# GpSimd's share of a split graph layer, dealt out two tiles at a time, and the residual sums moved between VectorE and GpSimd

## The diff under test

GpSimd's part of `a1` is now tiles 0 and 1 of five chunks (5, 8, 11, 14, 17) where it was tile 0 of ten. In the same five chunks VectorE makes two tiles of `a2` and GpSimd one; `TWO`, a list of six other chunks, goes away. The factor 0.9 is folded into the standard deviation of the normalisation. VectorE's sum with `large` now multiplies h0 by 0.1 itself; GpSimd no longer scales the base, and adds x to the finished `out_sb` in chunk 1 of the next block, after which the store starts. In the last block VectorE makes 0.1 h0 + x and adds `large` to it. The positions of the ten plain tiles and the chunks before which they are multiplied (`PLAIN_AHEAD`) are other ones; their number is the same. The part of block 0 that is done in fp32 ends at tile 43 instead of 44.

```diff
-PLAIN = (0, 4, 11, 18, 25, 32, 39, 43, 50, 54)
-PLAIN_AHEAD = (1, 1, 0, 1, 0, 1, 0, 1, 0, 1, 0, 1, 1, 0, 1, 1, 0, 0)
+PLAIN = (0, 4, 8, 15, 25, 32, 36, 46, 50, 57)
+PLAIN_AHEAD = (1, 1, 1, 0, 1, 0, 0, 1, 0, 1, 1, 0, 0, 1, 1, 0, 1, 0)
...
-POOLED = (3, 4, 6, 7, 9, 11, 12, 13, 15, 17)
-TWO = (4, 6, 10, 11, 15, 16)
+POOLED = (5, 8, 11, 14, 17)
...
-BASE_AT = (13, 15)
+XADD = 1
...
             def store(i):
-                sp.wait_ge(out_ready, i)
+                sp.wait_ge(out_summed, i)
...
             def leading_part(c):
-                nc.gpsimd.tensor_scalar(a1_sb[:, c % PARTS, 0:1, :], adj_of(c, 0, 1), BELOW, 1.0,
+                nc.gpsimd.tensor_scalar(a1_sb[:, c % PARTS, 0:2, :], adj_of(c, 0, 2), BELOW, 1.0,
                                         ALU.mult, ALU.mult).then_inc(a1_pool, 1)
...
-                n, t0 = chunk(i, c), 2 if c in TWO else 1
+                n, t0 = chunk(i, c), 2 if c in POOLED else 1
...
-                if c == base_at:
-                    nc.gpsimd.tensor_scalar(base_sb, base_sb, ALPHA, 1.0,
-                                            ALU.mult, ALU.mult).then_inc(base_scaled, 1)
-                if c == base_at + 1:
-                    pool.wait_ge(base_scaled, i + 1)
-                    nc.gpsimd.tensor_tensor(base_sb, base_sb, xrow_sb,
-                                            ALU.add).then_inc(base_summed, 1)
+                if c == XADD and not (isinstance(i, int) and i == 0):
+                    pool.wait_ge(base_loaded, i * 32)
+                    pool.wait_ge(out_ready, i)
+                    nc.gpsimd.tensor_tensor(out_sb, out_sb, xrow_sb, ALU.add).then_inc(out_summed, 1)
...
-                    if t == 0 and c in POOLED:
+                    if t == 1 and c in POOLED:
                         pe.wait_ge(a1_pool, pooled(i, c) + 1)
...
-                nc.scalar.activation(std[:, k0:k1], var[:, k0:k1], ACT.Sqrt).then_inc(std_ready, 1)
+                nc.scalar.activation(std[:, k0:k1], var[:, k0:k1], ACT.Sqrt,
+                                     scale=(1.0 - ALPHA) ** -2).then_inc(std_ready, 1)
...
-                t0 = 1 if c in POOLED else 0
+                t0 = 2 if c in POOLED else 0
                 nc.scalar.activation(a1_sb[:, c % PARTS, t0:WIDE, :], adj_of(c, t0), ACT.Copy,
...
             def add_large(i):
-                dve.wait_ge(base_summed, i)
+                dve.wait_ge(base_loaded, i * 32)
                 dve.wait_ge(d_used, chunk(i, 0))
-                nc.vector.scalar_tensor_tensor(base_sb, large[:, :], 1.0 - ALPHA, base_sb,
+                nc.vector.scalar_tensor_tensor(base_sb, base_sb, ALPHA, large[:, :],
                                                ALU.mult, ALU.add).then_inc(large_taken, 1)
...
+            def add_last():
+                dve.wait_ge(base_loaded, BLOCKS * 32)
+                nc.vector.scalar_tensor_tensor(base_sb, base_sb, ALPHA, xrow_sb,
+                                               ALU.mult, ALU.add).then_inc(base_summed, 1)
+                dve.wait_ge(base_summed, 1)
+                dve.wait_ge(d_used, chunk(BLOCKS, 0))
+                nc.vector.tensor_tensor(base_sb, large[:, :], base_sb, ALU.add).then_inc(large_taken, 1)
...
-                t1 = 2 if c in TWO else 1
+                t1 = 2 if c in POOLED else 1
                 nc.vector.tensor_tensor(a2_sb[:, c % SLOTS, 0:t1, :], adj_of(c, 0, t1),
                                         lead_of(c, 0, t1).bitcast(F32), ALU.subtract).then_inc(a2_dve, 1)
...
-            add_large(BLOCKS)
+            add_last()
             add_small(BLOCKS)
```

More of the change, by code:

```diff
@@ L42 @@
 FIRST = 12
-POOLED = (3, 4, 6, 7, 9, 11, 12, 13, 15, 17)
-TWO = (4, 6, 10, 11, 15, 16)
-EARLY_AT = (0, 6, 13, 20, 0, 6, 13, 19)
-EARLY_FREE = (0, 0, 0, 0, 2, 4, 6, 8)
+POOLED = (5, 8, 11, 14, 17)
+EARLY_AT = (0, 6, 12, 20, 0, 6, 13, 20)
+EARLY_FREE = (0, 0, 0, 0, 2, 6, 6, 8)
 EARLY = 27
-BASE_AT = (13, 15)
+XADD = 1
 SLOTS = 2
@@ L202, in gnn_layer @@
         d_used = sem("d_used")
-        base_scaled = sem("base_scaled")
         base_summed = sem("base_summed")
+        out_summed = sem("out_summed")
         large_taken = sem("large_taken")
@@ L262, in _ @@
                     load_block_unit(pair * 2 + 1, u, pair, 1)
-            store(BLOCKS)
+            sp.wait_ge(out_ready, BLOCKS)
+            sp.dma_start(out_t[BLOCKS - 1], out_sb).then_inc(stored, 16)
             sp.wait_ge(stored, 16 * (BLOCKS + 1))
@@ L279, in landed @@
             def landed(i, c):
-                u = first_tile(c) // TILES_U
-                pool.wait_ge(adj_loaded[u % RING], unit_landed(i, u))
+                u0, u1 = first_tile(c) // TILES_U, (first_tile(c) + 1) // TILES_U
+                pool.wait_ge(adj_loaded[u0 % RING], unit_landed(i, u0))
+                if u1 > u0:
+                    pool.wait_ge(adj_loaded[u1 % RING], unit_landed(i, u1))
             def leading_part(c):
-                nc.gpsimd.tensor_scalar(a1_sb[:, c % PARTS, 0:1, :], adj_of(c, 0, 1), BELOW, 1.0,
+                nc.gpsimd.tensor_scalar(a1_sb[:, c % PARTS, 0:2, :], adj_of(c, 0, 2), BELOW, 1.0,
                                         ALU.mult, ALU.mult).then_inc(a1_pool, 1)
             def trailing_parts(i, c):
-                n, t0 = chunk(i, c), 2 if c in TWO else 1
-                base_at = BASE_AT[isinstance(i, int) and i == 0]
+                n, t0 = chunk(i, c), 2 if c in POOLED else 1
                 if c + 1 in POOLED:
                     landed(i, c + 1)
-                if c == base_at:
-                    pool.wait_ge(base_loaded, i * 32 + 32)
                 pool.wait_ge(a1_ready, n + 1)
@@ L527, in inverse @@
                 dve.wait_ge(ln_step, n * STEPS + 4)
-                nc.vector.scalar_tensor_tensor(error[:, k0:k1], square[:, k0:k1], -0.5, var[:, k0:k1],
+                nc.vector.scalar_tensor_tensor(error[:, k0:k1], square[:, k0:k1], -0.5 * (1.0 - ALPHA) ** -2, var[:, k0:k1],
                                                ALU.mult, ALU.mult).then_inc(ln_step, 1)
@@ L565, in add_small @@
                 dve.wait_ge(stored, i * 16)
-                nc.vector.scalar_tensor_tensor(out_sb, small[:, :], (1.0 - ALPHA) * (HALF + 1.0), base_sb,
+                nc.vector.scalar_tensor_tensor(out_sb, small[:, :], HALF + 1.0, base_sb,
                                                ALU.mult, ALU.add).then_inc(out_ready, 1)
+            def add_last():
[5 more added lines that the diff above has]
+                nc.vector.tensor_tensor(base_sb, large[:, :], base_sb, ALU.add).then_inc(large_taken, 1)
             def trailing_parts(i, c, between=None):
```

## The computation

```python
# x: 8192 x 128, adj: 8192 x 8192, h0 = L0_gnn_h: 8192 x 128, all fp32
h   = jnp.maximum(_layernorm(x, axis=-1), 0.0)
out = x + (1.0 - 0.1) * (adj @ h) + 0.1 * h0
```

## The kernel as it stood

| what | value |
|---|---|
| median of 3 runs | 769.62 us |
| profiled execution: its time, its span | 769.74 us, 767.9 us |
| TensorE busy / granted clock | 757.9 us (99%) / 0.999 |
| VectorE, ScalarE, GpSimd busy | 738.8 (96%), 730.0 (95%), 691.6 us (90%) |
| one block, from line 566 at 394.61 us to line 566 at 440.93 us | 46.32 us |
| TensorE's share of the chain that ended last | 92% |
| DMA queue for adj, x, h0 | 95.5% of 16 engines' span |

### Profiler output for the unedited kernel

How to read it: one execution, slowest core, us unless ns; L and a number is a source line. 1 busy time by engine, 2 the same in 40 slices (tenths; PEclk the granted TensorE clock), 3 DMA queues, 4 the chain that set the end, 5 groups by cost and what they waited for, 6 DMA issues and landing times.

```text
span 767.9 us, 11722 instructions
## 1 busy us (share of the span) xinstructions
PE 757.9 (99%) x2968; PEld 548.8 (71%) x2968; DVE 738.8 (96%) x763; ACT 730.0 (95%) x634; POOL 691.6 (90%) x476
## 2 busy tenths in 40 slices
PE   8999999999999999999999999999999999999998
PEld 5546777777777777777777777777777777777775
DVE  6989999999999999999999999999999999999997
ACT  4899999999999999999999999999999999999995
POOL 0149999999999999999999999999999999999997
PEclk9999999999999999999999999999999999999999
DMA  8999999999999999999999999999999999999990
GB/s 356 419 417 379 374 381 354 402 382 380 371 357 404 369 388 392 365 394 364 384 390 373 371 365 402 373 379 383 366 384 384 399 370 362 395 353 402 387 377 14
DMA packets 45225, 285.33 MB, mean 372 GB/s; under 512 B 5152, under 2 KB 5152, under 8 KB 12448
## 3 DMA queue, kind: packets, MB, share of 16 engines
q1 hardware_dynamic: 45072, 285.23, 95.5%
q10 hardware_dynamic: 144, 0.00, 0.0%
HBM read 281.02 MB, written 4.19 MB: 371 GB/s over the span
## 4 chain that ended last, share of the span: by engine, by line
PE 92%; DVE 4%; DMA 1%; POOL 1%; issue 1%; SPq 0%; DVEq 0%; POOLq 0%
PE small L377 25%; PE large L358 25%; PE small L368 24%; PE large L351 17%; DMA room<-x_t 1%; DVE stats L492 1%; DVE e_sb L553 1%; DVE h_sb L548 1%; POOL a_sb L300 1%; POOL e_sb L277 0%; DVE square L523 0%; POOL a_sb L286 0%; DVE gap L500 0%; DVE var L511 0%; DVE error L528 0%
## 5 line engine op out<-in xcount | busy, mean ns | idle before, releaser
L300 POOL TENSOR_TENSOR a_sb<-adj_sb,a_sb 128x1024 fp32r<-128x1024 f32 (+1 forms) x276 | 558.3, 2040 | 12.3
L575 DVE SCALAR_TENSOR_TENSOR d_sb<-lead,adj_sb 128x1536 fp32r<-128x1536 f32 x276 | 482.9, 1750 | 1.3 <-PE large L358 0.4
L468 ACT ACTIVATE lead<-adj_sb 128x1536 fp32r<-128x1536 f32 x276 | 396.2, 1435 | 13.5 <-DVE a_sb L583 13.3
L473 ACT ACTIVATE a_sb<-adj_sb 128x1024 fp32r<-128x1024 f32 (+1 forms) x276 | 341.0, 1236 | 0.0
L358 PE MATMUL large<-d_sb,e_sb 128*128 128x512 f32 x828 | 297.8, 468 | 0.0
L377 PE MATMUL small<-a_sb,h_sb 128*128 128x512 f32 x828 | 236.9, 394 | 3.3 <-POOL a_sb L300 0.9
L583 DVE TENSOR_TENSOR a_sb<-adj_sb,lead 128x512 fp32r<-128x512 f32 (+1 forms) x276 | 235.6, 854 | 0.1
L368 PE MATMUL small<-a_sb,h_sb 128*128 128x512 f32 x828 | 234.0, 391 | 0.0
L358 PEld LDWEIGHTS large<-d_sb,e_sb 128*128 128x128 f32 x828 | 155.6, 188 | 96.5 <-issue 73.6
L377 PEld LDWEIGHTS small<-a_sb,h_sb 128*128 128x128 f32 x828 | 152.9, 188 | 46.6 <-issue 12.5
L368 PEld LDWEIGHTS small<-a_sb,h_sb 128*128 128x128 f32 x828 | 155.4, 188 | 34.7
(11 more groups left out here) (30 smaller groups left out, 96.9 us busy)
## 6 DMA issues: line engine op xcount, KB each, us to landing
adj_sb<-adj_t SPq DMA_DIRECT2D x256, 1024.0 KB, 7.3
room<-x_t SPq DMA_DIRECT2D x18, 256.0 KB, 6.9
room<-h_t SPq DMA_DIRECT2D x16, 256.0 KB, 6.2
out_t<-room SPq DMA_DIRECT2D x16, 256.0 KB, 6.7
room<-x_t SPq DMA_DIRECT2D x7, 512.0 KB, 13.4
touch<-adj_t ACTq DMA_DIRECT2D x1, 2.0 KB, 3.1
```

The lines of the kernel that those rows point to most:

```text
L300: nc.gpsimd.tensor_tensor(a2_sb[:, c % SLOTS, t0:WIDE, :], adj_of(c, t0), a1_sb[:, c % PARTS, t0:WIDE, :].bitcast(F32), ALU.subtract).then ...
L468: nc.scalar.activation(lead_of(c), adj_of(c), ACT.Copy, scale=BELOW).then_inc(lead_ready, 1)
L473: nc.scalar.activation(a1_sb[:, c % PARTS, t0:WIDE, :], adj_of(c, t0), ACT.Copy, scale=BELOW).then_inc(a1_ready, 1)
L575: nc.vector.scalar_tensor_tensor(d_sb[:, c % SLOTS, 0:WIDE, :], lead_of(c).bitcast(F32), 1.0 + 1.0 / HALF, adj_of(c), ALU.mult, ALU.subtra ...
```

## Timing with the edit

Run time went down by 1.2%.

The kernel after took 760.7 us (median; 760.49 to 760.76) against 770.19 us for the kernel before on the same chip: ratio 0.9879, 95% interval 0.9862 to 0.9896. That is faster by 9.5 us; 763.1 us was forecast, inside a range of 759.5 to 769.5.

The account below looks back on a forecast made before the run. GpSimd was taken to set the 46.32 us block, with TensorE close behind at 45.7. Saving 0.45 us over 15 blocks and a third of block 0 gives 7 us, less 0.5: 769.6 less 6.5 is 763.1 us, range 759.5 to 769.5.

Parts of the forecast that it names:

- GpSimd sets the block, TensorE's products leave at most 0.6 us a block to win: Each block: GpSimd, almost never idle, sets its 46.32 us; TensorE alone needs 45.7, so at most 0.6 can be won.
- Net 0.7 us less on GpSimd, so the block falls to 45.85 us: Each block: GpSimd's work drops to 45.6 us, so the block takes about 45.85 us, 0.45 less.
- The size of GpSimd's relief: GpSimd per block: a2 tile adds 1.1 us, a1 work falls from 7.05 to 5.9, h0 scaling saves 0.7; net 0.7 less.
- just under TensorE: GpSimd's work per block after the change: 45.6 us, slightly below TensorE's own 45.7 us.
- A third of block 0: First block: a third of it gains at the per-block rate of 0.45 us, counted with 15 full blocks for 7 us.
- the last block's extra sum gives back 0.5 us: Last block: an extra sum on VectorE costs some 0.5 us of the gain.
- The rival, a pair of a1 tiles as a lump that makes TensorE wait three times a block: Chunks without plain product: pair costs 1.24 us, TensorE waits about 0.3 us more three times; near 773 us, no chance given.

Follow-up runs that it names:

- the sums moved alone and VectorE's help earlier: Kernel before with residual sums moved and 0.9 folded, plus chunk 2 replacing chunk 16 in TWO (VectorE's two-tile chunks): 761.66 us, ratio 0.9896.

## Looking back

### Why the prediction was right, and which of its steps was not

**The main cause.** Before, TensorE waited in every block for parts of a2, the trailing part that GpSimd and VectorE make for it, because GpSimd delivered them late: its weight loads stood still for 0.28 us ahead of chunk 15's trailing products and for 0.51 us ahead of chunk 17's, the last of the 18. After, they do not, and a block fell from 46.3 us to 45.79, with 45.7 as the sum of TensorE's own products. That GpSimd was the limit is shown by moving one tile of a2 a block from VectorE to it: 785.96 us against 769.87 for the kernel before, 1.1 us more a block for 1.1 us of work. In these runs the gain came only with two things together: GpSimd's two steps on the base (0.1 h0 and + x) out of chunks 13 and 14, and GpSimd's work laid so that it keeps TensorE's pace in each part of the block. The first alone left the kernel at 769.87 us, ratio 0.9999; the pairs and the new order without it made 773.05 us, ratio 1.0042. The pairs themselves are not needed for most of it: with ten single tiles and the first thing done, moving one tile of a2 from chunk 2 to chunk 16 on GpSimd gave 761.66 us, ratio 0.9896, and the new places of the plain products instead gave 763.14, ratio 0.9915.

**"GpSimd sets the block, TensorE's products leave at most 0.6 us a block to win": right.** The block lost 0.49 us and stands less than 0.1 us above TensorE's own sum. GpSimd ran without a wait before and waits for TensorE now.

**"Net 0.7 us less on GpSimd, so the block falls to 45.85 us": the time was right, the argument was not enough.** It added up GpSimd's work over a block. Moving the sums alone takes 0.62 us and its gaps, about 0.8 us, off the same total and gave nothing, where this argument would have forecast about 7 us of gain: GpSimd got idle time of 0.95 us at the end of each block, while TensorE waited 0.18 to 0.41 us in each of chunks 3, 4, 8 and 9, after GpSimd's 1.3 us sum in chunk 1. With the same work on every engine, and only one tile of a2 moved on GpSimd from chunk 2 to chunk 16 (VectorE does the reverse), the kernel took 761.66 us. So 8 us hung on where 1.1 us of work lay, with two slots of a2 between the engines. The change as made does both: less work, and its pairs in every third chunk. That the forecast time held although nothing in its argument looked at places was in part luck.

**The size of GpSimd's relief was too small.** The prediction took 0.7 us off GpSimd's block; with 0.84 us of waits in 45.79 us it needs 44.95, about 1.3 us less than before. A pair takes 1.05 us where 1.1 was estimated, which is 0.25 us over five pairs. Most of the rest is gaps: each short instruction less also saves the gap of about 0.08 us behind it, not only the one ahead of it. So GpSimd did not end "just under TensorE", and the extra relief bought no time, since TensorE's own sum was then the limit.

Why pairs pay is in the durations: one a1 tile takes 0.62 us and two take 1.05, so each pairing saves 0.19 us and the gaps around one instruction, while a further tile of a2 adds 1.1 us to an instruction (1.30 to 2.41). Per element that is 0.85 ns for the one-input product and 2.16 ns for the two-input difference. The Trainium skill, page "GPSIMD Engine Reference", section 3.1, gives about 2.6 cycles an element for a two-input operation and puts it down to two reads that share a port; at the 1.2 GHz of its example that is an estimate of 2.17 ns, and the difference of our two rows, 2.16 ns, agrees.

**"A third of block 0" and "the last block's extra sum gives back 0.5 us": mis-sized.** Block 0 gave 1.8 us, not 0.15: its closing sum started at 70.68 us before and 68.90 us after. The cause is the same as in the other blocks: before, TensorE's loads for the trailing products of chunks 13 and 17 came 1.28 and 1.15 us late, right behind GpSimd's parts; after, both came without a wait. With the sums moved alone the one in chunk 17 was gone, and the closing sum started at 69.81. The last block's extra sum cost nothing that shows: VectorE was done with it before TensorE ended its last cross products, and waited for TensorE again after it. These two terms, 1.6 and 0.5 us, are most of the 2.4 us between forecast and measurement.

**The rival, a pair of a1 tiles as a lump that makes TensorE wait three times a block, did not happen.** In the kernel after, TensorE's trailing products waited once, 0.4 us, in the whole run. But its mechanism was real elsewhere: with GpSimd's scaling and sum left in chunks 13 and 14, TensorE lost 0.93 us at chunk 15 of each block.

The new places of the plain products were not priced at all. Put back alone in the finished kernel they cost 1.9 us (762.57 against 760.7); given to the kernel with the sums moved alone they won 6.7 us (763.14 against 769.87). The same edit has two prices because it removes two different waits: with the sums moved alone, TensorE's waits for GpSimd; in the finished kernel, a wait of 0.34 us a block of TensorE's first plain product for VectorE's sum with `large`. The fold of 0.9 into the normalisation was not tried by itself; it was part of the kernel with the sums moved, which gained nothing.

### What to carry to other kernels

When several engines are each within a per cent or two of the block's time and two or three slots lie between them, add up the work per stretch of a few chunks, not per block: draw the limiting engine's finish times beside the consumer's need, and look for lumps. An engine that waits in one place and is waited for in another of the same block has enough capacity in the wrong place, and moving one instruction can be worth as much as removing it. A part of a change that gives nothing by itself may still be necessary, so single-part runs are best read together with the place of the waits.

### What the runs showed of the hardware that was not expected

VectorE's sum of 0.1 h0 and x in the last block is the only VectorE instruction with both inputs in SBUF that runs beside GpSimd's two-input differences (the normalisation has others, before these start), and its time hangs on where GpSimd is. The kernel after's timeline:

```profile
752.33 1.29 POOL L299 TENSOR_TENSOR a_sb<-adj_sb,a_sb 128x512 fp32r<-128x512 f32 x1
752.37 1.80 DVE L568 SCALAR_TENSOR_TENSOR room<-room 128x512 f32<-128x512 f32 x1
754.33 0.69 DVE L572 TENSOR_TENSOR room<-large,room 128x512 f32<-128x512 f32 x1 [0.16 <-PE large L354]
```

The same with the sums moved alone and VectorE's help earlier:

```profile
752.32 2.40 POOL L298 TENSOR_TENSOR a_sb<-adj_sb,a_sb 128x1024 fp32r<-128x1024 f32 x1
...
752.93 2.34 DVE L567 SCALAR_TENSOR_TENSOR room<-room 128x512 f32<-128x512 f32 x1
```

It ends 0.55 us after GpSimd's instruction in both (754.17 and 753.62; 755.27 and 754.72), while the sum of the same size with one input in PSUM takes 0.69 us beside a working GpSimd (at 435.28 us) and 0.69 us at the very end, when GpSimd is done (at 755.67). How long the sum would take with GpSimd out of the way can be estimated from the normalisation, where the same operation with both inputs in SBUF took 0.95 us for 128x768 and 1.22 us for 128x1024: about 0.68 us for 128x512. It took 1.80 and 2.34. The Trainium skill, page "SBUF — State Buffer", section "Who interferes with whom", says that a VectorE instruction with two SBUF inputs contends with a GpSimd instruction that reads SBUF, by a lock that is held for a whole instruction, and that one with at most one SBUF input, outside VectorE's two-port modes, is free of this; the trace agrees with both. In the blocks every other VectorE instruction takes one of its inputs (`lead`, `large` or `small`) from PSUM.
